# A first sampling stage rebuilt: float32 convolution in two row halves, offsets checked on the convolution's output, row weights kept in PSUM, constants on a second queue, other counts of idle matmuls

## Chip, cores and metric

The kernel runs on one core of a Trainium2 chip. The metric is the device time of one execution in microseconds (us), as the median of several executions. One further execution was profiled; all rows below come from that one.

## The reference, cut to what matters

The input x is 8 images of 64 channels and 16 x 16 pixels. Four blocks follow one another. Each block adds a mixer on a normalised x to x, and then a mixture of 8 expert networks on a normalised x. The change is in the first mixer, a deformable sampling with 8 heads of 8 channels and 9 taps:

```python
z       = layernorm(x)                       # over the 64 channels, eps 1e-6
v       = Wv @ z                             # 64 x 64, per pixel
offsets = conv3x3(z, off_w)                  # 144 channels: head, tap, (x, y)
aw      = sigmoid(conv3x3(z, attn_w))        # 72 channels: head, tap
xp, yp  = pixel + offset * 0.5 * 15 * 2 / 16 # position in pixels
sampled = bilinear(v, xp, yp)                # zero outside the image
out     = Wo @ sum_over_taps(aw * sampled)
x       = x + out
```

After it come: router, top 2 of 8 experts and gelu network (block 1), a mixer that is one matmul and the second expert network (block 2), a 7 x 7 attention with its expert network (block 3), and an involution with a gathered swiglu network (block 4).

## The kernel before, in words

**Layout.** Two halves of four images share the 128 partitions: 64 channels of images 0 to 3, then 64 channels of images 4 to 7. A tile X, XC, Z is 128 x 1024, worked in NB = 2 blocks of 512 columns; `half(t, hf)` is one set of 64 partitions, `blk(t, b)` one block. Each engine has its own instruction stream, written in order in one function; semaphores S[...] order them, and SP's stream issues nearly all DMAs.

**First layernorm.** PE multiplies X with a centring matrix (L874), ACT squares (L701), PE sums the squares into a [128, 8] variance per block (L879), DVE adds eps (L1224), POOL raises to -0.5 (L588), DVE spreads that out (L1238), PE transposes it back (L892), DVE multiplies (L1243, tile Z). In the first layernorm alone PE also runs 16 one-column matmuls for a bias of the second expert network (L885, tile L1W, with LN1 as the other operand), and DVE makes a rounded and a rest part of the convolution's weights (CWH L1389, CWL L1392). `idle_turns(n, bank)` issues n useless matmuls of 512 columns (L863); LN_TURNS = 2 stand in each layernorm, TURNS[0] = 18 after the sampling, TURNS[1] = 15 after the attention.

**Convolution.** Z is written with a border into ZP as a rounded part (ACT, L725) and a rest (DVE, L1399), stacked over 128 partitions. For each of 8 groups g (two chunks of 108 output channels, two halves, two blocks) PE adds up 9 taps times (CWH, CWL), 18 one-pass float32r matmuls (L979). ACT adds the bias and writes CO (L730). SP stores each chunk of CO in one DMA to conv_scratch (L486) and loads it back as OFF, one DMA for each head, with 16 rows (image, row half) of 27 x 128 per head (L489). Meanwhile v goes through a bordered tile to DRAM and back as windows SVW (L475, L479, 16 DMAs).

**Sampling.** Offsets are small, so bilinear sampling is a sum over 25 shifts (ny, nx) of hat(y - ny) * hat(x - nx) * aw times a shifted window of v. ACT computes sigmoid (L735) and the hats HYS, HXS, two ACTIVATEs each (L738, L740), in the order HY0, HX0 to HX4, HY1 to HY4; each is 128 x 1152. DVE multiplies each row hat with aw (L1444), then for each shift makes a product PRD (L1449, 1152 columns); PE sums its 9 taps in PSUM (L989); DVE multiplies the window with that (L1463, 1024 columns). 17 of the 25 results are summed by POOL into SACC (L634), the others by PE (L995); at the end DVE adds PE's sum (L1469).

DVE runs this with a lead of two: `weight(n + 2)` stands ahead of L1463 of shift n. PRD has three buffers and PSUM three banks.

**A second path for large offsets.** If the largest offset is over two pixels, a general loop runs instead. DVE finds the maximum over OFF (L1429), PE transposes it (L983), DVE reduces it and writes a flag (L1431, L1432). SP waits for the flag (far_known), then issues four DRAM to DRAM copies of expert weights (L503 to L506). DVE reads the flag into a register after the last sum (L1473). In the profiled run the general loop did not run.

**Back to x.** SP stores SACC to acc_scratch (L508) and loads it back in channel layout in two DMAs (L512); PE multiplies with Wo (L1001) and DVE adds to X (L1381). The second layernorm (L874 again), the router and the experts follow (L900, L921, L927). `hidden` in the experts (L921) multiplies the two 64-partition halves one after the other into two PSUM banks, in plain float32, as do L863, L874, L967, L989 and L1021.

## Time and profile before

| what | us |
|---|---|
| median of 3 executions | 827.54 (826.87 to 828.63) |
| the profiled execution, its own time | 824.18 |
| its span, first to last instruction | 822.4 |
| start to the last convolution matmul | 68.7 |
| end of the convolution to the end of sampling | 108.2 |
| end of sampling to the end of the second layernorm's centring | 17.1 |
| mean granted TensorE clock, share of full speed | 0.954 |

TensorE is busy in 86% of the span, VectorE in 58%, ScalarE and GpSimd in 35% each. These shares are means over stages with different limits. A float32 matmul shows as two MATMUL records, so 18 useless matmuls are x36.

### The profile page before, as it was taken

What the parts mean: (1) busy time and instruction counts of PE and PEld (TensorE: products, weight loads), DVE (VectorE), ACT (ScalarE), POOL (GpSimd) and SP (SyncE); (2) the same over time, 40 slices, a digit from 0 to 9 for tenths busy, and PEclk for the clock granted to TensorE, in tenths of its full rate; (3) what the DMA queues carried; (4) which work ended last, traced back from release to release, by engine and by line L of the source; (5) the groups of instructions that cost most, each with busy time, mean ns of one, the idle gap of its engine ahead of it and who ended that gap; (6) DMA issues with size and microseconds to landing.
All of it is one profiled execution on the core that took longest, in us unless ns stands there. A gap on an engine that the chain in (4) does not pass through costs nothing.

```text
span 822.4 us, 12085 instructions
## 1 busy us (share of the span) xinstructions
PE 709.7 (86%) x4195; PEld 396.3 (48%) x4195; DVE 478.3 (58%) x766; ACT 291.8 (35%) x524; POOL 290.3 (35%) x230
## 2 busy tenths in 40 slices
PE   5993679898999889997558999899956978999996
PEld 4562658754333343333323444433231445888884
DVE  2300899943555565544998994654674764444452
ACT  1111920001665235653653000356535032444440
POOL 5000166641000141122993992100110503666651
PEclk9997798999999999999998999999987979999999
DMA  8155320011000001000300001001100036777743
GB/s 212 49 118 94 133 98 1 1 27 26 18 27 21 14 0 27 22 26 3 110 28 2 1 0 51 8 19 29 33 0 1 0 106 218 245 238 236 237 138 83
DMA packets 41179, 55.48 MB, mean 67 GB/s; under 512 B 11248, under 2 KB 32368, under 8 KB 40912
## 3 DMA queue, kind: packets, MB, share of 16 engines
q1 hardware_dynamic: 35464, 50.19, 20.9%
q0 software_dynamic: 2496, 3.84, 1.4%
q10 hardware_dynamic: 3168, 0.79, 0.4%
q8 instruction: 30, 0.49, 0.2%
q14 instruction: 21, 0.17, 0.1%
HBM read 46.21 MB, written 13.31 MB: 72 GB/s over the span
## 4 chain that ended last, share of the span: by engine, by line
PE 58%; DVE 23%; DMA 6%; issue 4%; POOL 4%; ACT 4%; SPq 1%; DVEq 0%; POOLq 0%; ACTq 0%
PE ps L921 11%; PE ps L927 10%; PE ps L1148 7%; DVE ARENA L1553 5%; PE ps L979 5%; PE ps L1170 4%; PE ps L1061 3%; DVE ARENA L1585 3%; PE ps L863 3%; PE ps L915 2%; DVE ARENA L1449 2%; POOL RSTD L588 2%; PE ps L1137 2%; PE ps L1103 1%; DMA LN<-in_ln 1%
## 5 line engine op out<-in xcount | busy, mean ns | idle before, releaser
L701 ACT ACTIVATE SQ<-ps 128x512 f32<-128x512 f32 x16 | 9.6, 597 | 209.6 <-PE ps L874 209.6
L863 PE MATMUL ps<-CST 128*128 128x512 f32 x160 | 78.8, 642 | 0.0
L715 ACT ACTIVATE GELT<-ps,B 128x512 f32<-128x512 f32 x96 | 58.2, 688 | 34.1 <-PE ps L921 34.0
L1365 DVE SCALAR_TENSOR_TENSOR HWTT<-ps,B,HWTT 128x512 f32<-128x512 f32 x48 | 36.0, 750 | 56.2 <-PE ps L927 55.5
L588 POOL TENSOR_TENSOR RSTD<-VEPS,NEGHALF 128x8 f32<-128x8 f32 x16 | 27.1, 1708 | 110.3 <-DVE VEPS L1224 101.8
L921 PE MATMUL ps<-Z,EW 64*128 64x512 f32 x256 | 64.5, 622 | 0.0
L1148 PE MATMUL ps<-ARENA 64*128 64x128 f32 x468 | 62.4, 280 | 1.7 <-DMA ARENA<-w_rows 1.0
L1661 DVE TENSOR_TENSOR ARENA<-ARENA,ps 128x512 f32<-128x512 f32 x39 | 26.8, 687 | 60.1 <-ACT ARENA L845 58.3
L1148 PEld LDWEIGHTS ps<-ARENA 64*128 64x128 f32 x468 | 55.0, 187 | 4.6 <-ACT ARENA L828 2.0
L658 POOL TENSOR_TENSOR ARENA<-ARENA 128x1024 f32<-128x1024 f32 x21 | 50.5, 2406 | 18.0 <-DVE ARENA L1585 16.8
L1585 DVE TENSOR_TENSOR ARENA<-ARENA,ps 128x1024 f32<-128x1024 f32 x48 | 54.4, 1210 | 3.8 <-ACT ps L780 3.8
L684 POOL DMA_INDIRECT GZ<-z_rows,ROWS x39 | 37.9, 972 | 52.1 <-PE ps L1137 27.4
L634 POOL TENSOR_TENSOR ARENA<-ARENA,XC 128x1024 f32<-128x1024 f32 x8 | 25.8, 3227 | 79.5 <-DVE XC L1463 79.0
L1151 PE MATMUL ps<-ARENA 64*128 64x128 f32 x390 | 53.8, 282 | 0.0
L989 PE MATMUL ps<-ARENA,CST 128*128 128x128 f32 x306 | 41.7, 298 | 13.8 <-DVE ARENA L1449 13.4
L1361 DVE COPY HWTT<-ps 128x512 f32<-128x512 f32 x48 | 33.2, 692 | 34.4 <-PE ps L915 33.0
L863 PEld LDWEIGHTS ps<-CST 128*128 128x128 f32 x160 | 31.3, 203 | 38.1 <-issue 38.1
L1061 PE MATMUL ps<-ARENA,CST 128*128 128x512 f32 x108 | 48.8, 596 | 0.8 <-DVE ARENA L1585 0.8
L610 POOL CAST SELE<-SEL 128x128 fp32r (+1 forms) x24 | 7.3, 310 | 116.8 <-PE ps L915 114.9
L1553 DVE SCALAR_TENSOR_TENSOR ARENA<-ARENA,RPK,ps 128x512 f32<-128x512 f32 x65 | 43.7, 782 | 6.9 <-ACT ARENA L759 6.2
L989 PEld LDWEIGHTS ps<-ARENA,CST 128*128 128x128 f32 x306 | 39.2, 209 | 15.7 <-DVE ARENA L1449 15.6
L927 PE MATMUL ps<-GELT,EW 128*64 128x512 f32 x192 | 46.5, 605 | 0.0
(251 smaller groups left out, 1430.1 us busy)
## 6 DMA issues: line engine op xcount, KB each, us to landing
ARENA<-w_rows SPq DMA_DIRECT2D x39, 576.0 KB
EW<-in_experts SPq DMA_DIRECT2D x24, 128.5 KB, 2.1
w_rows<-in_swiglu SPq DMA_DIRECT2D x2, 1536.0 KB
z_rows<-ARENA SPq DMA_DIRECT2D x4, 512.0 KB, 4.5
ARENA<-v_scratch SPq DMA_DIRECT2D x32, 55.0 KB
conv_scratch<-ARENA SPq DMA_DIRECT2D x2, 864.0 KB
ARENA<-conv_scratch SPq DMA_DIRECT2D x8, 216.0 KB, 5.8
EW<-in_experts SPq DMA_DIRECT2D x24, 64.0 KB, 1.8
```

Of the source, the lines that this page charges most:

```text
L588: pool.tensor_tensor(RSTD[:, gs], VEPS[:, gs], NEGHALF[:, gs], ALU.pow).then_inc(S["ln_rstd"], 1)
L658: pool.tensor_tensor(OACC, OACC, POOL_RING[at % RING], ALU.add).then_inc(S["pvprod_used"], 1)
L715: act.activation(GEL[u % 8], PS[u % 4][:], ACT.Gelu, bias=B1[:, bass.ds(i * 8 + (m * 16 + (u // 8) * 2 + chunk), 1)]).then_inc(S["gelu_don ...
L863: nc.tensor.matmul(PS[bank][:], IDENT, CST[:, 0:BLK], start=True, stop=True, skip_group_check=True)
L921: nc.tensor.matmul(PS[2 * chunk + hf][:], half(w1, hf)[:, chunk * P:(chunk + 1) * P], half(blk(Z, b), hf), start=True, stop=True).then_inc ...
L927: mm = nc.tensor.matmul(PS[4 + b][hf * C:(hf + 1) * C, :], EW[slot][:, EW_W2 + chunk * C:EW_W2 + (chunk + 1) * C], GEL[4 * b + 2 * chunk + ...
L989: mm = nc.tensor.matmul(PS[n % 3][:, 0:HPIX], IDENT, PRD[n % 3][:, k * HPIX:(k + 1) * HPIX], start=(k == 0), stop=(k == TAPS - 1))
L1061: mm = nc.tensor.matmul(PS[6 + h][:], IDENT, PE_RING[at % RING][:, h * BLK:(h + 1) * BLK], start=(at == 0), stop=(at == len(PE_POS) - 1), ...
L1148: return nc.tensor.matmul(bank[:, col:col + P], w[0:C, chunk * P:(chunk + 1) * P], z[0:C], start=True, stop=True)
L1151: return nc.tensor.matmul(bank[:, col:col + P], w[C:P, chunk * P:(chunk + 1) * P], z[C:P], start=True, stop=True)
L1553: dve.scalar_tensor_tensor(score_products(t), keys, RPK[:, kk:kk + 1], PS[6 + t % 2][:].rearrange("p (a x) -> p a x", x=W // 2), ALU.add, ...
L1585: dve.tensor_tensor(dst.rearrange("p (c y x) -> p c y x", c=16, y=4), vw[:, :, ky:ky + 4, kx:kx + W], w_, ALU.mult).then_inc(S[ready], 1)
```

## The change

The edits are all in the first block, but for one count of idle matmuls in the third. The convolution runs in plain float32 on the two 64-partition halves instead of a rounded and a rest part on 128, and ACT and DVE write one bordered copy each. The one-column matmuls for the bias (L885) move behind the convolution. CST is loaded by ACT's queue; two matmuls on a zeroed tile stand at PE's start. CO is stored block by block. The largest offset is taken from CO, ahead of the wait for OFF. DVE computes the hat HY0, the other nine stay on ACT. The row weight (hat times aw) goes to PSUM (YW), where all products read it. POOL takes 16 sums, PE 9. The flag is read earlier. SACC is stored in its own order and loaded by 16 smaller DMAs on SP's and ACT's queues. TURNS[0] is 10 instead of 18, TURNS[1] is 11 instead of 15.

```diff
-POOL_SUMS = 17
+POOL_SUMS = 16
...
-        PS = [ctx.enter_context(nc.psum_tensor(f"ps{i}", [P, BLK], F32)) for i in range(8)]
+        PSA = ctx.enter_context(nc.psum_tensor("psall", [P, 8 * BLK], F32))
+        PS = [PSA[:, i * BLK:(i + 1) * BLK] for i in range(8)]
...
-        TURNS = (18, 15, 3, 7, 6, 9)
+        TURNS = (10, 11, 3, 7, 6, 9)
...
-        acc_d = nc.dram_tensor("acc_scratch", (C, N_IMG * PIX), F32).ap()
+        acc_d = nc.dram_tensor("acc_scratch", (P, HD * HPIX), F32).ap()
...
+        def comb_rows(hf, n):
+            return half(XC, hf)[:, n * HPIX:(n + 1) * HPIX]
+
+        def acc_rows(hf, n):
+            return dram(acc_d, (hf * 8 + n) * HD * HPIX, [[16 * HD * HPIX, HEADS], [HPIX, HD], [1, HPIX]])
... SP
-            sp.dma_start(CST[:], d["cst"][:, 0:int(C_END)]).then_inc(S["const_loaded"], 16)
...
-            sp.wait_ge(S["lnb_ready"], 1)
             for ch in range(2):
-                sp.wait_ge(S["co_done"], 4 * (ch + 1))
-                sp.dma_start(conv_d[ch * CCH:(ch + 1) * CCH, :], CO[:, ch, :]).then_inc(S["co_stored"], 16)
-                sp.wait_ge(S["co_stored"], 16 * (ch + 1))
+                for b in range(NB):
+                    sp.wait_ge(S["co_done"], 4 * ch + 2 * (b + 1))
+                    sp.dma_start(conv_d[ch * CCH:(ch + 1) * CCH, :].rearrange("c (h x) -> c h x", h=HALVES)[:, :, b * BLK:(b + 1) * BLK],
+                                 CO[:, ch, :].rearrange("c (h x) -> c h x", h=HALVES)[:, :, b * BLK:(b + 1) * BLK]).then_inc(
+                                     S["co_stored"], 16)
+                sp.wait_ge(S["co_stored"], 32 * (ch + 1))
...
-            sp.dma_start(dram(acc_d, 0, [[HD * HPIX, HEADS], [C * HPIX, 16], [1, HD * HPIX]]),
-                         SACC[:].rearrange("p c x -> p (c x)")).then_inc(S["acc_stored"], 16)
+            sp.dma_start(acc_d, SACC[:].rearrange("p c x -> p (c x)")).then_inc(S["acc_stored"], 16)
             sp.wait_ge(S["acc_stored"], 16)
-            for hf in range(HALVES):
-                sp.dma_start(half(XC, hf).rearrange("p (n x) -> p n x", x=HPIX),
-                             dram(acc_d, hf * C * COLS, [[HPIX, C], [C * HPIX, 8], [1, HPIX]])).then_inc(S["comb_loaded"], 16)
+            for n in range(8):
+                sp.dma_start(comb_rows(0, n), acc_rows(0, n)).then_inc(S[f"comb_loaded{n // 4}"], 16)
... ACT
+            act.dma_start(CST[:], d["cst"][:, 0:int(C_END)]).then_inc(S["const_loaded"], 16)
             layernorm(0)
...
+            act.wait_ge(S["far_in"], 1)
-            for xy, hats, n in [(1, HYS, 0)] + [(0, HXS, n) for n in range(len(DISP))] + [(1, HYS, n) for n in range(1, len(DISP))]:
+            for xy, hats, n in [(0, HXS, n) for n in range(len(DISP))] + [(1, HYS, n) for n in range(1, len(DISP))]:
...
+            act.wait_ge(S["acc_stored"], 16)
+            for n in range(8):
+                act.dma_start(comb_rows(1, n), acc_rows(1, n)).then_inc(S[f"comb_loaded{n // 4}"], 16)
... PE
+                    pe.wait_ge(S["setup_done"], 2)
+                    for _ in range(2):
+                        nc.tensor.matmul(PS[7][:], KVQ[:, 0:P], KVQ[:, 0:BLK], start=True, stop=True, skip_group_check=True)
                     pe.wait_ge(S["x_loaded"], 32)
...
+            for g in range(0, 8, 2):
+                chunk, b = g // 4, g // 2 % 2
...
                 for tap in range(TAPS):
+                    for hf in range(HALVES):
...
+                        mm = nc.tensor.matmul(PS[(g + hf) % 4][0:CCH, :], half(CW, hf)[:, o:o + CCH], win, start=(tap == 0),
+                                              stop=(tap == TAPS - 1))
...
+            pe.wait_ge(S["l1w_loaded"], 32)
+            for n in range(E * HCH):
+                mm = nc.tensor.matmul(PS[5][:, n:n + 1], L1W[:, n * P:(n + 1) * P], LN1[0:C, n // HCH:n // HCH + 1], start=True, stop=True)
+            mm.then_inc(S["lnb_ready"], 1)
...
-            pe.wait_ge(S["comb_loaded"], 32)
-            for b in range(NB):
+            for b in range(NB):
+                pe.wait_ge(S[f"comb_loaded{b}"], 128)
                 nc.tensor.matmul(PS[b][:], BD[:, P:2 * P], blk(XC, b), start=True, stop=True).then_inc(S["mix_ready"], 1)
... DVE
+            for n in range(2):
+                dve.wait_ge(S["co_done"], 4 * (n + 1))
+                ch.mark(dve.tensor_reduce(FAR[0:CCH, n:n + 1], CO[:, n, :], AX.X, ALU.max, apply_absolute_value=True))
...
             dve.wait_ge(S["off_loaded"], 16 * HEADS)
-            dve.tensor_reduce(FAR[:, 0:1], OFF[:, 0:2 * TAPS, :], AX.XY, ALU.max, apply_absolute_value=True).then_inc(S["far_in"], 1)
...
+            first = HYS[:, 0, :]
+            ch.link(dve.tensor_scalar(first, OFF[:, TAPS:2 * TAPS, :].rearrange("p a b -> p (a b)"), PX,
+                                      CST[:, C_DISP:C_DISP + 1], ALU.mult, ALU.add))
+            ch.link(dve.scalar_tensor_tensor(first, first, -1.0, first, ALU.mult, ALU.min))
+            ch.link(dve.tensor_scalar(first, first, 1.0, 0.0, ALU.add, ALU.max))
...
+            YW = PSA[:, 3 * BLK:3 * BLK + TAPS * HPIX]
...
-                    ch.link(dve.tensor_tensor(HYS[:, ny, :], HYS[:, ny, :], aw, ALU.mult))
+                    ch.link(dve.tensor_tensor(YW, HYS[:, ny, :], aw, ALU.mult))
...
-                dve.tensor_tensor(PRD[n % 3], HYS[:, ny, :], HXS[:, nx, :], ALU.mult).then_inc(S["prd_ready"], 1)
+                dve.tensor_tensor(PRD[n % 3], YW, HXS[:, nx, :], ALU.mult).then_inc(S["prd_ready"], 1)
```

## Rows read from the trace of the kernel before

**Rows 1.** The chain of waits in order of time: start us, us, what.

```profile
15.49 6.99 PE ps L885 x32
...
31.26 37.43 PE ps L979 x144
...
69.42 4.66 DMA conv_scratch<-ARENA
...
75.48 7.17 DMA ARENA<-conv_scratch
...
178.08 6.08 DMA acc_scratch<-ARENA
...
498.97 12.88 PE ps L863 x30
```

**Rows 2.** Timeline, 0 to 32 us: start us, us, engine, line, operation, tiles, count.

```profile
7.28 3.75 PE L874 MATMUL ps<-X,CST 128*128 128x512 f32 x4 [7.28 <-DMA CST<-in_cst]
...
10.82 3.41 PE L879 MATMUL ps<-CST,SQ 128*128 128x2 f32 x16
...
22.40 3.78 PE L863 MATMUL ps<-CST 128*128 128x512 f32 x4
```

**Rows 3.** Window at the start: us, busy by engine, PEclk, DMA share, GB/s.

```profile
3.00:4.00 1.00, 0.00 (x0) 0.00 (x0) 0.00 (x0) 0.00 (x0) 1.00 (x3) 1.00 0.98 266
```

**Rows 4.** Timeline of the sixth layernorm and the transfers ahead of it.

```profile
501.80 0.33 SPq L531 DMA_DIRECT2D o_scratch<-ARENA  x1
...
504.43 2.62 SPq L534 DMA_DIRECT2D SQ<-o_scratch  x4
...
509.11 0.69 DVE L1599 TENSOR_TENSOR X<-X,SQ 128x512 f32<-128x512 f32 x1 [0.46 <-DMA SQ<-o_scratch]
511.68 1.88 PE L874 MATMUL ps<-X,CST 128*128 128x512 f32 x4
...
515.13 3.25 POOL L588 TENSOR_TENSOR RSTD<-VEPS,NEGHALF 128x8 f32<-128x8 f32 x2 [16.00 <-DVE VEPS L1224]
```

**Rows 5.** PE in the timeline, 104 to 215 us, and one row of the chain (L1021).

```profile
131.45 4.18 PE L989 MATMUL ps<-ARENA,CST 128*128 128x128 f32 x36
135.47 1.88 PE L995 MATMUL ps<-SQ,CST 128*128 128x512 f32 x4
...
172.56 15.61 PE L863 MATMUL ps<-CST 128*128 128x512 f32 x36
...
191.95 1.98 PE L874 MATMUL ps<-X,CST 128*128 128x512 f32 x4 [0.78 <-DVE X L1381]
...
213.57 1.99 PE L921 MATMUL ps<-Z,EW 64*128 64x512 f32 x8
...
383.31 3.45 PE ps L1021 x8
```

**Rows 6.** DVE in the timeline of the sampling.

```profile
94.50 1.22 DVE L1463 TENSOR_TENSOR ARENA<-ARENA,ps 128x1024 f32<-128x1024 f32 x1
95.63 1.35 DVE L1449 TENSOR_TENSOR ARENA<-ARENA 128x1152 f32<-128x1152 f32 x1
96.90 1.21 DVE L1463 TENSOR_TENSOR XC<-ARENA,ps 128x1024 f32<-128x1024 f32 x1
...
119.37 3.38 DVE L1449 TENSOR_TENSOR ARENA<-ARENA 128x1152 f32<-128x1152 f32 x1
...
175.56 1.28 DVE L1469 TENSOR_TENSOR ARENA<-ARENA,ps 128x512 f32<-128x512 f32 x2 [3.55 <-POOL ARENA L634]
```

**Rows 7.** The sampling's three stretches as windows; columns as in Rows 3.

```profile
82.64:94.50 11.86, 4.84 (x22) 4.55 (x23) 8.32 (x8) 11.67 (x11) 0.00 (x0) 0.50 0.24 85
94.50:172.01 77.51, 67.19 (x462) 56.87 (x462) 76.60 (x52) 12.59 (x11) 48.15 (x15) 0.96 0.13 49
172.01:176.86 4.85, 4.85 (x13) 2.10 (x12) 1.29 (x3) 0.00 (x0) 3.44 (x2) 1.00 0.00 0
```

**Rows 8.** L1463 by tile: count, shortest/median/longest ns, first and last start us.

```profile
L1463 DVE TENSOR_TENSOR Z<-ARENA,ps x8: 1206/1207/1222, 104.1 to 170.8; 128x1024 f32<-128x1024 f32 x8
```

More of the change, by code:

```diff
@@ L211, in program @@
         GAIN = sb("GAIN", [P, 2])
-        CWH = sb("CWH", [P, TAPS * CONV_OUT], F32R)
-        CWL = sb("CWL", [P, TAPS * CONV_OUT], F32R)
+        CW = sb("CW", [P, TAPS * CONV_OUT])
+        L1W = sb("L1W", [C, E * HID])
         CB = sb("CB", [CCH, 2])
-        ZP = [sb(f"ZP{hf}", [P, HIMG * P18 * P18], F32R) for hf in range(HALVES)]
+        ZP = sb("ZP", [P, HIMG * P18 * P18])
         FAR = sb("FAR", [P, 2])
@@ L409, in img, with zp_in @@
             return blk(t, b).rearrange("c (n y x) -> c n y x", n=2, y=H)
-        def zp_in(hf, b, part):
-            v = half(ZP[hf], part).rearrange("c (n y x) -> c n y x", n=HIMG, y=P18)
+        def zp_in(b):
+            v = ZP.rearrange("c (n y x) -> c n y x", n=HIMG, y=P18)
             return v[:, 2 * b:2 * b + 2, 1:1 + H, 1:1 + W]
@@ L576, in _ @@
             pool.memset(NEGHALF[:], -0.5).then_inc(S["setup_done"], 1)
+            pool.memset(KVQ[:], 0.0).then_inc(S["setup_done"], 1)
             pool.memset(VPADT, 0.0).then_inc(S["setup_done"], 1)
             pool.memset(WTS[:].bitcast(F32), 0.0).then_inc(S["setup_done"], 1)
-            pool.memset(KVQ[:], 0.0).then_inc(S["setup_done"], 1)
-            for hf in range(HALVES):
-                pool.memset(ZP[hf][:].bitcast(F32), 0.0).then_inc(S["setup_done"], 1)
-            pool.wait_ge(S["setup_done"], 6)
+            pool.memset(ZP[:], 0.0).then_inc(S["setup_done"], 1)
+            pool.wait_ge(S["setup_done"], 5)
             def layernorm(i):
@@ L717, in experts @@
                                            S["gelu_done"], 1)
+            act.dma_start(CST[:], d["cst"][:, 0:int(C_END)]).then_inc(S["const_loaded"], 16)
             layernorm(0)
-            act.wait_ge(S["setup_done"], 6)
-            for b in range(NB):
-                act.wait_ge(S["z_ready"], b + 1)
-                for hf in range(HALVES):
-                    act.activation(zp_in(hf, b, hf), img(half(Z, hf), b), ACT.Copy).then_inc(S["zp_hi"], 1)
+            act.wait_ge(S["setup_done"], 5)
+            act.wait_ge(S["z_ready"], 1)
+            act.activation(zp_in(0), img(Z, 0), ACT.Copy).then_inc(S["zp_ready"], 1)
             act.wait_ge(S["mix_loaded"], 48)
@@ L880, in layernorm @@
                     mm.then_inc(S["ln_var"], 1)
-                if i == 0:
-                    pe.wait_ge(S["l1w_loaded"], 32)
-                    for n in range(E * HCH):
-                        mm = nc.tensor.matmul(PS[5][:, n:n + 1], L1W[:, n * P:(n + 1) * P], LN1[0:C, n // HCH:n // HCH + 1], start=True, stop=True)
-                    mm.then_inc(S["lnb_ready"], 1)
                 idle_turns(LN_TURNS, 7)
@@ L996, in _ @@
                                               stop=(n - 2 == PE_SHIFTS[-1]))
+                        if b == 0 and n - 2 == PE_SHIFTS[-1]:
+                            mm.then_inc(S["smp_used"], 1)
                     mm.then_inc(S["smp_used"], 1)
             idle_turns(TURNS[0], 4)
-            pe.wait_ge(S["comb_loaded"], 32)
             for b in range(NB):
+                pe.wait_ge(S[f"comb_loaded{b}"], 128)
                 nc.tensor.matmul(PS[b][:], BD[:, P:2 * P], blk(XC, b), start=True, stop=True).then_inc(S["mix_ready"], 1)
@@ L1386, in _ @@
             centre(0)
-            raw = ARENA[:, 0:TAPS * CONV_OUT]
-            dve.wait_ge(S["conv_w_loaded"], 16)
-            dve.tensor_copy(CWH[:], raw).then_inc(S["conv_w_ready"], 1)
             variance(0, 1e-6)
-            dve.wait_ge(S["conv_w_ready"], 1)
-            dve.tensor_tensor(CWL[:], raw, CWH[:].bitcast(F32), ALU.subtract).then_inc(S["conv_w_ready"], 1)
             normalise(0)
+            dve.wait_ge(S["setup_done"], 5)
             dve.wait_ge(S["z_ready"], 2)
-            for b in range(NB):
-                for hf in range(HALVES):
-                    dve.wait_ge(S["zp_hi"], 2 * b + hf + 1)
-                    dve.tensor_tensor(zp_in(hf, b, 1 - hf), img(half(Z, hf), b), zp_in(hf, b, hf).bitcast(F32),
-                                      ALU.subtract).then_inc(S["zp_ready"], 1)
-            dve.wait_ge(S["setup_done"], 6)
+            dve.wait_ge(S["zp_ready"], 1)
+            dve.tensor_copy(zp_in(1), img(Z, 1)).then_inc(S["zp_ready"], 1)
             vp = VPADT.rearrange("c (n y x) -> c n y x", n=HIMG, y=SPH)
```

62 lines of the change are left out of this document (32 added, 30 removed).

## The prediction

> **What bounds the kernel now.** I read the chain of waits first, then the timeline of its first 215 us, windows over single stretches, and at last the attention's end, where the other count of idle matmuls is changed. The reader is to see that the block's chain passes from engine to engine. At the start PE's order sets it: L885 runs from 15.49 to 22.47 [rows 1], and everything behind it on PE waits. Then comes the convolution with 37.43 us, then a store and a load, from 69.42 to 82.65 [rows 1]. Then ACT's hats: ten whole ACTIVATEs fill 11.67 of 11.86 us, a pair of them 2.33 us [rows 7]. From 94.50 to 172.01 us DVE is busy for 76.60 of 77.51 us [rows 7]. After that a store and a load of SACC lie on the chain [rows 1], and near 500 us PE works off 15 idle matmuls, 12.88 us, while X was complete at 509.80 [rows 1, 4].
>
> The sum is made against the profiled execution's own time, 824.18 us, span 822.4. The median, 827.54, is 0.4% above it; I take the saving from the median.
>
> **Start to convolution.** L885 goes, the casts of weights go, and Z is copied once for each block instead of split. What must still come first is X and CST. CST's move to ACT's queue I cost at nothing: from 3 us on the transfers already fill the DMA engines, share 0.98 [rows 3], so L874 starts at about 7.0 instead of 7.28. The Trainium skill, "DMA: Bandwidth & Descriptors" (Issuing engines are not separate DMA queues), says that transfers from several engines run on the same 16 DMA engines and that a second queue saves only issue time. By that rule the sum below stays as it is; if the second queue brought bandwidth of its own, the 1.2 us that CST's 0.31 MB (128 x 607 float32) take at 266 GB/s [rows 3] would go, and the sum would be 783.8.
>
> The clock is the unknown. L874 took 3.75 us for four records, 0.94 each, and the idle turns at 22.40 the same [rows 2], where 36 such records later took 15.61 us, 0.43 each [rows 5]: the start ran at the lower level, 1.2 GHz. The two matmuls on zeros have nearly all the time up to 7.0 to themselves. If they lift the clock, L874 takes 1.88 us as later [rows 4] and L879 half of its 3.41 [rows 2]; POOL begins when one block is through both, at about 9.9, and its two powers, 3.25 us in a row [rows 4], end at 13.2. If they don't, L874 and L879 end at 13.9 and the two idle turns behind them, four records of 0.86 [rows 2], at 17.4. From there to the convolution it was 5.1 us (26.18 to 31.26 [rows 1, 2]); I estimate 1.5 of them for the second copies of the split, and 0.8 less again where the first block's transposes lie under POOL's second power. So the convolution starts at 16.0 or at 21.0. The rows don't decide; I take the middle, 18.5 instead of 31.26.
>
> **Convolution.** 144 one-pass matmuls of 0.26 us become 72 float32 ones on 64 partitions. The experts' `hidden` is the nearest row: four such matmuls, both halves in turn into two banks, in 1.99 us with entry and exit [rows 5], 0.50 each, while one on 128 partitions takes 15.61/18 = 0.87 [rows 5]. So the halves run side by side: 36 pairs at 0.87 are 31.2 us, at `hidden`'s own rate 35.8. I take 31.2, as 18 matmuls follow without entry and exit. The windows' short rows cost nothing in float32: L1021 reads such rows at 3.45/8 = 0.43 a record [rows 5]. The end moves from 68.69 to 49.7, -19.0.
>
> **To OFF.** Both last groups end together, so ACT has one bias more, +0.7 (the 0.73 between convolution and store [rows 1]). The last store is half as large: between 2.6 us (o_scratch, 501.80 to 504.43 [rows 4]) and the 4.66 of before; I take 3.4. The eight loads are unchanged. Together -0.5. The maximum over CO, twice 2048 columns at the rate of L1449, 2 x 2.3 us [rows 6], behind L885's 3.5 (half of 6.99 [rows 1]) and a little more on PE and DVE, ends some 9.5 us after the convolution and OFF lands 13.4 after it (1.4 + 3.4 + the 8.6 from 74.08 to 82.65 [rows 1]), so it is covered by that transfer; without the cover it would cost the excess alone. It also lets SP's copies of expert weights start while OFF still flows; they are queued behind it, and I cost this at nothing (bound +2).
>
> **Hats.** ACT makes one pair less ahead of the first sum, DVE makes HY0 meanwhile in three instructions of at most 1.35 us each (L1449's length [rows 6]), covered by sigmoid and HX0 on ACT (3.5 us). From OFF to the first L1463 it takes 9.65 instead of 11.86 us, -2.2.
>
> **The 25 shifts.** A free L1463 advances DVE by 1.13 us and a free L1449 by 1.27 [rows 6]. 25 of the one, 22 of the other and 4 row weights at 1.4 are 61.9 us; the stretch took 77.51 [rows 7]. The 15.6 us between are row weights and products stretched to as much as 3.38 us [rows 6] while POOL adds; L1463, with one operand in PSUM, is not stretched: eight that feed POOL take 1.21 to 1.22 us [rows 8]. With YW in PSUM the products are of that kind. The four row weights stay exposed: between 0 and 4.1 us, I take 2.5. Now PE is close: three shifts are 3 x 2.01 + 1.72 = 7.75 us [rows 5], DVE's 7.2 + 0.8 for row weights. I add 1.5 us of waits, which gives 65.9, -11.6; bounds 62 and 72 (half of the stretching stays).
>
> **To the end of sampling.** POOL's last sums go; the end is L995 of shift 24 (1.88 [rows 5]) and a DVE addition of 0.7: 2.8 instead of 4.85 [rows 7], -2.0.
>
> **Back to x.** From the last addition (176.84 [rows 6]) to the end of L874 (193.93 [rows 5]) it was 17.1 us. Now: 0.2 to the store's issue instead of 1.2 (178.08 [rows 1]), as the flag is read under the wait for PE; the store 2.6, since SACC goes out in its own order as o_scratch does [rows 4] instead of 6.08 scattered [rows 1] (bounds 2.6 and 6.1); eight issues for each queue at 0.65, where four for each queue had landed by 509.11, 4.7 us after the first issue [rows 4], so the second four by 7.3; L1001 of block 1 and L874, 2.7. That is 12.8, -4.3. The 10 idle matmuls, 8.7 us, last until the first four have landed and leave PE about 1 us idle ahead of block 1, so the clock is held.
>
> **The attention's end.** 11 idle matmuls end 3.4 us earlier; but the second block of X is complete at 509.80 [rows 4], and its L874 then starts at once instead of at 512.7: -2.85.
>
> Sum: -19.0 - 0.5 - 2.2 - 11.6 - 2.0 - 4.3 - 2.85 = -42.5, to 781.7 for the profiled time and 785.0 for the median.
>
> **The rivals.**
> - *The halves take turns on PE.* Then 72 x 0.87 = 62.6 us, 31.4 more: 816. Against it: `hidden` at 0.50 each [rows 5]. Chance 0.05.
> - *The products stay stretched,* because POOL's adds, not the operand's place, set DVE's pace. The 11.6 us come back: 797. For it: nothing but that the product's other operand and its output stay where they were; against it: L1463, which differs from it only in the PSUM operand. 0.13.
> - *The store of SACC stays at 6.08 us,* and the 10 idle matmuls no longer reach the landing, so that L1001, L874 and L879 run at the lower level (each doubled, 3 us): 3.5 + 3 = 6.5, to 791. 0.13.
> - *The other side: DVE's products in PSUM.* If each product takes the worst row's 3.38 us [rows 6] instead of 1.35, for instance because PE writes its sums into PSUM at the same time, 25 x 2.03 = 51 us are added: 835, slower. It decides from 42.5/25 = 1.7 us more for each product. L1463, which reads PSUM under the same PE work at 1.22 us, speaks against it. 0.02.
> - *The gain is eaten by waits that I don't see,* within 0.2% of no change: 0.01.
>
> **How the numbers follow.** My forecast has 0.66, its own range 777 to 794: 2.5 us each way from the clock at the start, up to 4.6 from the convolution's rate, 4 to 6 from the shifts. The two rivals at 791 and 797 lie within 776 to 800, which leaves out the serial halves, the slower case, and tails of the forecast, about 0.15. About 0.2% of the time, 1.7 us, is what a measurement can tell from no change. Faster 0.97, same 0.01, slower 0.02.
>
> **What would show it.** Convolution starting between 16 and 21 us and 31 us long; records of its two halves starting in pairs; products of 1.35 us while POOL runs, POOL's adds shorter than the 3.2 of before (48.15/15 [rows 7]); the first shift under 10 us after OFF; the store of SACC near 2.6 us; at most 2 us of idle PE ahead of L1001; X's second block met by L874 at once near the attention's end. The forecast is wrong if the convolution takes 36 us or more, if products over 2 us stay frequent, or if PE rather than DVE paces the shifts by more than 4 us.

## The result and the profile after

| | before | changed |
|---|---|---|
| first measurement, median | 828.01 us (4 executions, 826.87 to 828.63) | 789.41 us (4, 785.02 to 792.51) |
| second measurement, median | 827.22 us (11, 824.57 to 832.24) | 789.12 us (6, 783.44 to 798.84) |
| ratio, 95% interval | | 0.9531 [0.9471, 0.9592] and 0.9538 [0.9504, 0.9572] |
| the profiled execution, its own time and span | 824.18 and 822.4 us | 792.51 and 790.7 us |

The kernel is 38 us faster, 4.6%; 785.0 was forecast. (One execution of the second measurement, 798.84 us, counts as slow and is left out of its ratio.) The other executions of the changed kernel spread by 1% and mostly follow their mean granted clock (783.4 us at 0.955, 791.5 at 0.945). So what an edit of 1 to 3 us does is read below from its stage in the profiles, and not from the medians.

The chain of waits of the changed kernel, up to the second layernorm (start us, us, what):

```profile
21.20 31.16 PE psall L985 x144
...
53.62 5.90 DMA conv_scratch<-ARENA
60.92 8.88 DMA ARENA<-conv_scratch
...
146.27 3.75 DMA acc_scratch<-ARENA
...
155.91 2.28 DMA XC<-acc_scratch
158.24 2.08 PE psall L1014 x2
160.31 2.38 PE psall L885 x4
```

Set against [rows 1]: L885 of before is gone from the front (it is L991 now, and L885 is the centring), the convolution takes 31.2 instead of 37.4 us. But the store of the convolution takes 5.90 us for half the bytes that took 4.66, and the second layernorm's L885 begins with the clock at its lower level, 1.2 GHz (at half from 158.1 to 161.5 us). The same stretch cut into stages, as windows (us, busy us of PE, PEld, DVE, ACT and POOL with instructions, PEclk, DMA share, GB/s): store of the convolution to OFF's landing, then, behind 10.0 us of hats, the shifts from the first L1484 (L1463 before) on, the end of sampling, back to x.

```profile
53.62:69.81 16.19, 2.48 (x21) 2.13 (x20) 5.08 (x6) 1.28 (x1) 0.00 (x0) 0.56 0.83 128
...
79.83:143.05 63.22, 62.45 (x464) 54.25 (x462) 62.12 (x51) 12.08 (x11) 37.56 (x15) 1.00 0.10 35
143.05:145.96 2.91, 2.91 (x9) 1.36 (x8) 1.38 (x3) 0.00 (x0) 0.00 (x0) 1.00 0.00 0
145.96:162.67 16.71, 13.42 (x29) 5.32 (x27) 1.56 (x3) 0.60 (x1) 0.00 (x0) 0.90 0.20 64
```

The last three answer to 77.51, 4.85 and 17.1 us of before [rows 5 to 7]. The shifts gave most, and there DVE (62.1 of 63.2 us) and PE (62.5) are now both full. What became of DVE's and POOL's instructions in them shows in the groups by line and shape (count, busy us, mean ns, idle time before them):

```profile
L1470 DVE TENSOR_TENSOR ARENA<-psall,ARENA 128x1152 f32<-128x1152 f32 x15 | 20.3, 1350 | 0.1
...
L1465 DVE TENSOR_TENSOR psall<-ARENA 128x1152 f32<-128x1152 f32 x4 | 5.7, 1432 | 0.0
```

```profile
L638 POOL TENSOR_TENSOR ARENA<-ARENA,XC 128x1024 f32<-128x1024 f32 x8 | 20.0, 2497 | 64.2 <-DVE XC L1484 63.7
```

No product (L1470) is stretched any more: the longest of the 25 takes 1.36 us, where it was 3.39 before. POOL's sums take 2.5 us on average instead of 3.2 [rows 7].

By the end of the second layernorm's L885 the profile is 31.3 us ahead of before, at the end of the kernel 31.7. The second profile of the same kernel (below) is 37.6 and 40.7 us ahead. Of the 6.3 us between the two at L885, 4.6 are the clock at the start and 1.2 the way to OFF.

### The profile page after: what moved, and what is told of

Same layout as the page of the kernel before. It is cut to its first block, busy times and chain, and to the rows that moved or that the text cites. A ratio compares the mean times of both kernels' runs of the same rounds, so it can differ in the third digit from the quotient of the medians.

```text
span 790.7 us, 12062 instructions
## 1 busy us (share of the span) xinstructions
PE 692.5 (88%) x4179; PEld 376.7 (48%) x4179; DVE 464.1 (59%) x766; ACT 287.2 (36%) x519; POOL 273.9 (35%) x228
## 3 DMA queue, kind: packets, MB, share of 16 engines
q10 hardware_dynamic: 3888, 1.36, 0.8%
## 4 chain that ended last, share of the span: by engine, by line
PE 54%; DVE 26%; issue 6%; DMA 6%; POOL 4%; ACT 2%; ACTq 1%; SPq 0%; DVEq 0%; POOLq 0%
PE psall L926 11%; PE psall L932 11%; PE psall L1161 7%; DVE ARENA L1573 6%; DVE ARENA L1605 4%; PE psall L985 4%; PE psall L1183 4%; PE psall L920 2%; POOL ARENA L662 2%; PE psall L1150 2%; DVE ARENA L1470 2%; POOL RSTD L592 2%; PE psall L885 2%; PE psall L1000 1%; PE psall L871 1%
## 5 line engine op out<-in xcount | busy, mean ns | idle before, releaser
L719 ACT ACTIVATE GELT<-psall,B 128x512 f32<-128x512 f32 x96 | 58.1, 688 | 33.7 <-PE psall L926 33.6
L871 PE MATMUL psall<-CST 128*128 128x512 f32 x136 | 69.0, 653 | 0.0
L926 PE MATMUL psall<-Z,EW 64*128 64x512 f32 x256 | 66.0, 635 | 0.0
L1161 PE MATMUL psall<-ARENA 64*128 64x128 f32 x468 | 62.4, 280 | 2.1 <-DMA ARENA<-w_rows 1.3
L1161 PEld LDWEIGHTS psall<-ARENA 64*128 64x128 f32 x468 | 55.0, 187 | 5.0 <-ACT ARENA L836 2.5
L662 POOL TENSOR_TENSOR ARENA<-ARENA 128x1024 f32<-128x1024 f32 x21 | 50.5, 2405 | 18.6 <-DVE ARENA L1605 17.2
L1605 DVE TENSOR_TENSOR ARENA<-ARENA,psall 128x1024 f32<-128x1024 f32 x48 | 54.4, 1206 | 3.8 <-ACT psall L788 3.8
L1164 PE MATMUL psall<-ARENA 64*128 64x128 f32 x390 | 53.8, 282 | 0.0
L1000 PE MATMUL psall<-ARENA,CST 128*128 128x128 f32 x306 | 38.5, 285 | 15.4 <-DVE ARENA L1470 15.3
L1074 PE MATMUL psall<-ARENA,CST 128*128 128x512 f32 x108 | 48.9, 597 | 0.9 <-DVE ARENA L1605 0.8
L1573 DVE SCALAR_TENSOR_TENSOR ARENA<-ARENA,RPK,psall 128x512 f32<-128x512 f32 x65 | 43.6, 776 | 6.2 <-ACT ARENA L767 6.2
L932 PE MATMUL psall<-GELT,EW 128*64 128x512 f32 x192 | 46.5, 605 | 0.0
L1164 PEld LDWEIGHTS psall<-ARENA 64*128 64x128 f32 x390 | 46.3, 187 | 0.0
L1000 PEld LDWEIGHTS psall<-ARENA,CST 128*128 128x128 f32 x306 | 37.0, 200 | 16.4 <-DVE ARENA L1470 16.3
```

The costliest lines, as they stand in the source:

```text
L662: pool.tensor_tensor(OACC, OACC, POOL_RING[at % RING], ALU.add).then_inc(S["pvprod_used"], 1)
L719: act.activation(GEL[u % 8], PS[u % 4][:], ACT.Gelu, bias=B1[:, bass.ds(i * 8 + (m * 16 + (u // 8) * 2 + chunk), 1)]).then_inc(S["gelu_don ...
L871: nc.tensor.matmul(PS[bank][:], IDENT, CST[:, 0:BLK], start=True, stop=True, skip_group_check=True)
L926: nc.tensor.matmul(PS[2 * chunk + hf][:], half(w1, hf)[:, chunk * P:(chunk + 1) * P], half(blk(Z, b), hf), start=True, stop=True).then_inc ...
L932: mm = nc.tensor.matmul(PS[4 + b][hf * C:(hf + 1) * C, :], EW[slot][:, EW_W2 + chunk * C:EW_W2 + (chunk + 1) * C], GEL[4 * b + 2 * chunk + ...
L1000: mm = nc.tensor.matmul(PS[n % 3][:, 0:HPIX], IDENT, PRD[n % 3][:, k * HPIX:(k + 1) * HPIX], start=(k == 0), stop=(k == TAPS - 1))
```

## Experiments

Stages are given in us; "OFF" is the time from the last convolution matmul to OFF's landing (17.5 in the first profile, 16.3 in the second), "return" that from the last addition to the end of L885 (16.7 and 16.5).

**The unaltered kernel again, no matmuls on zeros, five of them.** Three kernels ask what the clock does at the start.

> The changed kernel unaltered. Its four executions so far lie at 785.0 and 786.3, and twice at 792.5 us; the profiled one (792.5) has the clock at full for 4.5 to 7.9 us, at half until 18.1, and starts the convolution at 21.1 us. Theory: the executions differ by whether TensorE's clock is held over the idle stretch between the two matmuls on zeros and the arrival of X (then the convolution starts near 16 us, and the execution takes about 786), so that this run again shows both values and little between. Rival: the two values are noise spread over the kernel; then times fill the gap between 786 and 792.

> Without the two matmuls on zeros. Theory (they decide the clock at the start): the first matmul is L885 on X, the clock is at half there, L885 takes 3.75 us as in the kernel before instead of 3.19, the convolution starts at 21 to 22 us and all executions lie near 792 or 793 us. Rival (they do nothing; the clock comes from elsewhere): times as of the unaltered kernel, some at 785.

```diff
-                    for _ in range(2):
-                        nc.tensor.matmul(PS[7][:], KVQ[:, 0:P], KVQ[:, 0:BLK], start=True, stop=True, skip_group_check=True)
```

> Five matmuls on zeros instead of two: two at 1.7 us each and three at 0.87 end at 7.6 us, 0.35 behind the arrival of X at 7.24, so no idle stretch is left ahead of L885. Theory: the clock is held, L885 takes 1.9 us, the four records of the idle turns 1.7, the convolution starts at 16 to 16.5 us, and all executions lie near 786 us. Rival: the clock falls at 7.9 us although TensorE is busy; then the convolution starts at 21.4 us and the time is 793.

```diff
-                    for _ in range(2):
+                    for _ in range(5):
```

PE's timeline at the start, first in the first profile of the changed kernel, then in its second, then without the matmuls on zeros (start us, us, line, tiles, count, idle time before and its releaser):

```profile
1.57 3.41 PE L877 MATMUL psall<-KVQ 128*128 128x512 f32 x4 [1.57 <-POOL KVQ L582]
...
7.24 3.19 PE L885 MATMUL psall<-X,CST 128*128 128x512 f32 x4 [2.27 <-DMA X<-in_x]
...
10.22 3.41 PE L890 MATMUL psall<-CST,SQ 128*128 128x2 f32 x16
```

```profile
6.41 1.98 PE L885 MATMUL psall<-X,CST 128*128 128x512 f32 x4 [1.28 <-DMA X<-in_x]
8.23 1.94 PE L890 MATMUL psall<-CST,SQ 128*128 128x2 f32 x16
...
16.53 6.70 PE L985 MATMUL psall<-ZP,CW 64*108 64x512 f32 x30
```

```profile
6.86 3.75 PE L883 MATMUL psall<-X,CST 128*128 128x512 f32 x4 [6.86 <-DMA X<-in_x]
...
22.07 1.11 PE L983 MATMUL psall<-ZP,CW 64*108 64x512 f32 x4
```

The same program started the convolution at 21.1 us in one execution and at 16.5 in the next: where PE idled 2.27 us behind the zeros, L890 ran at 1.2 GHz, where it idled 1.28 us, at 2.4 GHz. Of the eight profiles with two matmuls on zeros, six have L885 at 2.4 GHz (1.98 us), behind idle stretches of 1.25 to 1.89 us, and start the convolution at 16.5 to 17.3. But in one of the kernels below (whole chunks) L885's place takes 3.65 us behind a stretch of 1.48, and the convolution starts at 18.6; so the length of the stretch alone does not decide, and what does is not shown. Without the zeros the first rows all ran at 1.2 GHz (L883 3.75 us) and the convolution began at 22.1. With five, L885 came late (8.37 us, as the zeros ended after X) and the convolution began at 18.4 with the clock held. So the clock moves this stage by some 5 us, but 22.1 without the zeros is still 9.2 us ahead of before; what the moved bias matmuls [rows 1] and the single copies of weights and of Z give of that, no run shows apart. For the whole time the theory falls: the second measurement has not two values with a gap between, but 783.4, 787.0, 787.8, 790.4 and 791.5 us; without zeros it is 789.78 us (786.18 to 795.24), with five 788.95 (784.89 to 793.37). The clock falls in some ten later places too, at other instants in each profile, and these 5 us drown in it.

**Fourteen idle turns behind the sampling instead of ten.**

```diff
-        TURNS = (10, 11, 3, 7, 6, 9)
+        TURNS = (14, 11, 3, 7, 6, 9)
```

> TURNS[0] = 14 instead of 10: the idle turns end 3.5 us later, at 157.3 instead of 153.8 us, between the landings of SACC's two halves (155.5 and 158.2), so the two gaps of 1.7 and 1.6 us on TensorE go. Theory: the clock no longer falls at 158.1; the second L1014 takes 0.9 instead of 2.1 us, L885 1.9 instead of 2.6, so the kernel ends 1.5 to 2 us earlier (if nothing later takes it back). Rival: the loads alone set this stretch and the clock falls anyway; then the time is that of the unaltered kernel, or up to 1 us longer.

PE's timeline in the changed kernel, then with fourteen:

```profile
145.07 8.75 PE L871 MATMUL psall<-CST 128*128 128x512 f32 x20
155.48 1.13 PE L1014 MATMUL psall<-XC,BD 128*128 128x512 f32 x2 [1.67 <-DMA XC<-acc_scratch]
...
158.24 2.08 PE L1014 MATMUL psall<-XC,BD 128*128 128x512 f32 x2 [1.63 <-DMA XC<-acc_scratch]
160.10 2.57 PE L885 MATMUL psall<-X,CST 128*128 128x512 f32 x4
```

```profile
141.92 12.18 PE L871 MATMUL psall<-CST 128*128 128x512 f32 x28
153.94 2.09 PE L1014 MATMUL psall<-XC,BD 128*128 128x512 f32 x4
155.86 2.07 PE L885 MATMUL psall<-X,CST 128*128 128x512 f32 x4
```

After two idle gaps of 1.67 and 1.63 us the second L1014 takes 2.08 us, nearly twice the first's 1.13; with no gap both take 2.09 together and the return is 15.1 us instead of 16.7, as the theory had it. The time, 791.41 us, ratio 0.9567 [0.9537, 0.9597], doesn't show it: in that profile the next fall of the clock lasted from 166.2 to 173.0 us, twice as long as that from 171.7 to 175.1 in the changed kernel, so that what the clock gave back here it took there.

**The row weight back in SBUF.**

```diff
-                    ch.link(dve.tensor_tensor(YW, HYS[:, ny, :], aw, ALU.mult))
+                    ch.link(dve.tensor_tensor(HYS[:, ny, :], HYS[:, ny, :], aw, ALU.mult))
...
-                dve.tensor_tensor(PRD[n % 3], YW, HXS[:, nx, :], ALU.mult).then_inc(S["prd_ready"], 1)
+                dve.tensor_tensor(PRD[n % 3], HYS[:, ny, :], HXS[:, nx, :], ALU.mult).then_inc(S["prd_ready"], 1)
```

> The row weight goes back to SBUF (in place of its hat), from where the products read it; all else as in the changed kernel. Theory (an operand in PSUM keeps VectorE's products from being stretched by GpSimd's adds): products of 2.4 to 3.4 us return while GpSimd adds, GpSimd's adds take 2.4 to 3.2 us, the 25 shifts take 72 to 77 us instead of 63, and the time rises from 789 to 798 to 803 us. Rival (the shorter stretch comes from the other counts of sums, 16 and 9, or from waits that went): the shifts stay within 63 to 66 us and the time within 788 to 792.

The groups of this kernel in the shifts (DVE, then POOL), and the window from the first L1484 to the last addition:

```profile
L1470 DVE TENSOR_TENSOR ARENA<-ARENA 128x1152 f32<-128x1152 f32 x15 | 28.5, 1897 | 0.1
...
L1465 DVE TENSOR_TENSOR ARENA<-ARENA 128x1152 f32<-128x1152 f32 x4 | 8.5, 2132 | 0.0
```

```profile
L638 POOL TENSOR_TENSOR ARENA<-ARENA,XC 128x1024 f32<-128x1024 f32 x8 | 25.8, 3228 | 62.6 <-DVE XC L1484 62.1
```

```profile
75.57:156.78 81.21, 69.84 (x471) 58.58 (x471) 78.77 (x53) 11.98 (x11) 49.25 (x15) 0.97 0.08 28
```

81.2 us instead of 66.1, and 804.63 us, ratio 0.9698 [0.963, 0.9766]. One operand's place makes 15 us; before, the same window took 82.4 (77.51 + 4.85 [rows 7]), so the other counts of sums and the early flag are worth about 1. When both operands of the product lie in SBUF, whichever of the two begins second is stretched: here each of the ten products that begin while a sum runs takes 2.38 to 3.39 us, and each of the eight sums that begin while a product runs takes 3.35 instead of 2.36. In the changed kernel the ten products that begin while a sum runs take 1.35 or 1.36, two of them with 2.2 us of the sum still to come, and the sums that begin while a product runs take 2.36 to 2.39. Where two operands still lie in SBUF, in the row weight (L1465), the changed kernel shows the same: POOL's sum that begins just behind its start takes 3.35 us.

```profile
99.25 1.42 DVE L1465 TENSOR_TENSOR psall<-ARENA 128x1152 f32<-128x1152 f32 x1
```

```profile
97.08 2.36 POOL L638 TENSOR_TENSOR ARENA<-ARENA,Z 128x1024 f32<-128x1024 f32 x1 [2.35 <-DVE Z L1484]
99.53 3.35 POOL L638 TENSOR_TENSOR ARENA<-ARENA,XC 128x1024 f32<-128x1024 f32 x1
```

The Trainium skill, "SBUF — State Buffer" (Who interferes with whom), says that a VectorE instruction with two inputs in SBUF contends with a GpSimd instruction that reads SBUF, that one with a single SBUF input does not, outside two-port modes, which `tensor_tensor` does not have, and that the order of issue decides who waits. These runs agree with all three.

**SACC scattered by one store and back by two loads, as before.**

```diff
-            sp.dma_start(acc_d, SACC[:].rearrange("p c x -> p (c x)")).then_inc(S["acc_stored"], 16)
+            sp.dma_start(dram(acc_d, 0, [[HD * HPIX, HEADS], [C * HPIX, 16], [1, HD * HPIX]]),
+                         SACC[:].rearrange("p c x -> p (c x)")).then_inc(S["acc_stored"], 16)
...
-            for n in range(8):
-                sp.dma_start(comb_rows(0, n), acc_rows(0, n)).then_inc(S[f"comb_loaded{n // 4}"], 16)
+            for hf in range(HALVES):
+                sp.dma_start(half(XC, hf).rearrange("p (n x) -> p n x", x=HPIX),
+                             dram(acc_d, hf * C * COLS, [[HPIX, C], [C * HPIX, 8], [1, HPIX]])).then_inc(S["comb_loaded0"], 16)
...
```

> SACC goes out scattered by one DMA and comes back by two, as in the kernel before; the rest as changed. From the last addition to the end of the second layernorm's L885 the changed kernel took 16.7 and 16.5 us in its two profiles, the kernel before 17.1. Theory (the store in order saves 2.3 us, but the sixteen small loads take 8.1 us where two took about 7, so that only some 1 us is left of the rebuilding): store 6.1, loads 7, stretch 17 to 18.5 us, time 0 to 2 us above the changed kernel. Rival (sixteen loads on two queues are the quicker way, and the gain is eaten by TensorE's clock): stretch 19 us or more.

The chain of this kernel, a window in its loads, and a window in the sixteen loads of the changed kernel:

```profile
141.77 5.93 DMA acc_scratch<-ARENA
...
148.47 4.08 DMA XC<-acc_scratch
```

```profile
149.50:151.00 1.50, 0.00 (x0) 0.00 (x0) 0.00 (x0) 0.00 (x0) 0.00 (x0) 1.00 1.00 259
```

```profile
152.00:154.00 2.00, 1.82 (x5) 0.51 (x3) 0.00 (x0) 0.00 (x0) 0.00 (x0) 1.00 0.29 82
```

The return is 17.7 us (141.46 to 159.19), within what the theory gave; the time, 790.11 us, ratio 0.9543 [0.9468, 0.9618], is that of the changed kernel. But the "about 7" for two loads in my expectation was wrong: they land 4.8 us after the first issue (147.72 to 152.55), at up to 259 GB/s, where the sixteen, at 82 GB/s, need 8.2. The sixteen are bound by their issue, some 0.7 us each on either queue, while the DMA engines are busy for 29% of the window; the run with four loads below bears this out. The store in order saved 2.2 us, and the sixteen loads gave back 3.4. That the return is longer here all the same comes from PE's idle gap of 3.28 us ahead of L1013: L1013 and L884 behind it run in part at the lower clock and take 6.6 us, where the same work took 4.0 in the run with fourteen turns.

**Each chunk of CO in one DMA; the copies of expert weights late.** Two kernels ask why store and loads between the convolution and OFF are slower than before.

```diff
-                for b in range(NB):
-                    sp.wait_ge(S["co_done"], 4 * ch + 2 * (b + 1))
...
+                sp.wait_ge(S["co_done"], 4 * (ch + 1))
+                sp.dma_start(conv_d[ch * CCH:(ch + 1) * CCH, :], CO[:, ch, :]).then_inc(S["co_stored"], 16)
```

> Each chunk of CO goes out in one DMA behind its fourth bias, as before, instead of in two by blocks. The last store of the changed kernel took 5.9 and 5.1 us for half the bytes that took 4.66 before. Theory (its pieces of 2 KB, 216 of them, cost more than 108 of 8 KB, so the halving of the bytes buys nothing): the store takes 4.5 to 5 us, 0.1 to 1.4 us less. Rival (it is slowed by the loads of the first chunk, which still run): the store of twice the bytes takes 6 us or more.

```diff
+            sp.wait_ge(S["off_loaded"], 16 * HEADS)
             sp.wait_ge(S["far_known"], 1)
```

> SP waits for all of OFF before it issues the four DRAM to DRAM copies of expert weights; the rest as changed. Theory (the copies, which the early flag lets in while OFF still flows, slow its last loads): the four last loads of OFF take 8.6 us as in the kernel before, instead of 10.3 and 9.9, the first L1484 comes 1.3 to 1.7 us earlier after the convolution; the copies end later, which the 63 us of shifts hide. Rival (the loads are slower for another reason, such as the order in which CO was stored): they stay at 10 us.

The chain of the kernel with whole chunks, then of that with late copies:

```profile
51.10 5.66 DMA conv_scratch<-ARENA
```

```profile
49.25 5.86 DMA conv_scratch<-ARENA
...
56.51 9.46 DMA ARENA<-conv_scratch
```

Neither of my theories held. The whole chunk takes 5.66 us, less than the half chunk's 5.90 and more than before; the loads take 10.9 us (55.12 to 65.97) with no copy in flight. Times: 792.38 us, 0.9544 [0.9473, 0.9615], and 787.4 us, 0.9504 [0.9443, 0.9565]; neither can be told from the changed kernel's. Both causes stayed open; three of the four runs that follow bear on them.

**The kernel before with TURNS[1] = 11 alone.**

```diff
-        TURNS = (18, 15, 3, 7, 6, 9)
+        TURNS = (18, 11, 3, 7, 6, 9)
```

> The kernel before with TURNS[1] = 11 instead of 15 alone. First question: theory (PE's queue of idle matmuls ends 3.4 us earlier, and X's second block is there) gives 2.8 to 3.4 us less at the attention's end, so about 824.5 us where the kernel before takes 827 to 829; rival (the clock falls ahead of L874 and takes it back): 827 or more. Second question: in the profile of before the four last loads of OFF took 8.6 us at 122 to 135 GB/s, and the store of a chunk 4.66; in six profiles of changed kernels the loads took 9.9 to 11.1 and the store 5.1 to 5.9, whatever else was undone. Theory (the slower transfers belong to the run or chip of a profile): here the loads take 9.8 us or more as well. Rival (they belong to the changed program): 8.6 us and 4.7 here.

825.54 us against 828.41, ratio 0.9976 [0.9947, 1.0005]: the 2.9 us that the theory gives, but not clear of noise, as the interval just reaches 1. The stage shows it better: DVE completes X, and L874 starts behind it at once.

```profile
511.65 0.69 DVE L1599 TENSOR_TENSOR X<-X,SQ 128x512 f32<-128x512 f32 x1 [0.69 <-DMA SQ<-o_scratch]
...
512.40 1.12 PE L874 MATMUL ps<-X,CST 128*128 128x512 f32 x2 [0.26 <-DVE X L1599]
```

From the issue of SQ's loads to the end of L874 it takes 6.6 us here and in the changed kernel, 9.1 before. For the second question, the DMA issues of this kernel, then of the unaltered changed kernel (KB each, median us from issue to landing):

```profile
z_rows<-ARENA SPq DMA_DIRECT2D x4, 512.0 KB, 4.5
...
ARENA<-conv_scratch SPq DMA_DIRECT2D x8, 216.0 KB, 6.0
```

```profile
z_rows<-ARENA SPq DMA_DIRECT2D x4, 512.0 KB, 5.4
...
ARENA<-conv_scratch SPq DMA_DIRECT2D x8, 216.0 KB, 6.7
```

The rival holds: the slower transfers belong to the changed program, and not only between the convolution and OFF. The stores of z_rows, 470 us behind the change and untouched by it, are 20% slower as well (5.4 against 4.5 us).

**The convolution's halves one after the other.**

```diff
                 for tap in range(TAPS):
                     for hf in range(HALVES):
```
becomes
```diff
                 for hf in range(HALVES):
                     for tap in range(TAPS):
```

> The changed kernel with the two 64-partition halves of each convolution group one after the other (nine taps of one half, then nine of the other) instead of in turn tap by tap. Theory (two float32 matmuls on different halves of the partitions run side by side only when they stand next to each other in PE's order): 72 matmuls at 0.87 us, the convolution takes up to 62 us instead of 31.2, and the time rises by 27 to 31 us to about 818. Rival (a matmul on 64 partitions costs half by itself, whatever stands next to it): 31 to 33 us and 789.

PE's timeline at its start, and the chain behind it:

```profile
17.21 13.32 PE L985 MATMUL psall<-ZP,CW 64*108 64x512 f32 x36
```

```profile
68.70 3.81 DMA conv_scratch<-ARENA
```

The convolution takes 50.7 us, between both theories, and the time is 804.81 us, 0.9757 [0.9702, 0.9811]. 18 matmuls take 12.7 us (a quarter of 50.7), where tap by tap they take 7.8 and one behind the other 18 x 0.87 = 15.7. The two halves do run side by side, but only where PE has them next to each other. The records' starts show it: tap by tap they come in pairs, 0.01 us apart; here they come 0.43 us apart, and only at a change of half do some four of the new half start within 0.1 us of one of the old, which gains some 1.5 us each time. This run also gives the store alone: here the loads of the first chunk had landed at 59.3 us, and half a chunk went out in 3.81 us. In the other kernels they were still in flight when the store began (landing 2.3 us behind its issue in the first profile, 1.5 in the second, whose store took 5.06).

**Four larger loads of SACC, four matmuls on zeros, eleven idle turns.**

```diff
-        acc_d = nc.dram_tensor("acc_scratch", (P, HD * HPIX), F32).ap()
+        PITCH = (C + 8) * HPIX
+        acc_d = nc.dram_tensor("acc_scratch", (16, PITCH), F32).ap()
...
-            for n in range(8):
-                sp.dma_start(comb_rows(0, n), acc_rows(0, n)).then_inc(S[f"comb_loaded{n // 4}"], 16)
+            for b in range(NB):
+                sp.dma_start(comb_rows(0, b), acc_rows(0, b)).then_inc(S[f"comb_loaded{b}"], 16)
...
```

> The changed kernel with SACC's return put otherwise: stored scattered again, but with rows 36 KB apart in DRAM instead of 32, and loaded by four DMAs of 128 KB, one for each half and block, on the two queues, in place of sixteen of 32 KB; four matmuls on zeros instead of two and eleven idle matmuls instead of ten. Theory (the sixteen loads are bound by their issue, 0.6 to 0.7 us each at 85 GB/s, where two large ones ran at up to 272): the loads land 4 to 5 us after their issue instead of 8.1. The store: 3.7 us if the distance of 32 KB between neighbouring rows made the scattered one slow, 5.9 us if scattering itself does. From the last addition to the end of L885: 11 to 12.5 us in the first case, 13 to 14.5 in the second, instead of 16.5; the time 783 to 786 us. Rival (the loads are bound by DRAM or by landing, not by issue): the stretch stays at 16 us or more, the time at 788 to 790.

```profile
142.33 5.95 DMA acc_scratch<-ARENA
...
148.30 3.39 DMA XC<-acc_scratch
```

The second case of the theory: the first block's loads land 3.4 us after their issue, the second's 4.4, where the sixteen took 8.2, and the return is 13.7 us, 2.8 less. The distance of 36 KB does nothing for the store, and why scattering makes it slow stays open. The three edits act together here; the part of the loads is read from the stage. The time, 789.73 us (781.71 to 790.61), 0.9531 [0.9487, 0.9575], again shows less than the stage.

**The same, with ARENA moved by 160 bytes.**

```diff
-        FAR = sb("FAR", [P, 2])
+        FAR = sb("FAR", [P, 42])
```

> The kernel with four loads of SACC and one more edit: 160 bytes of padding per partition ahead of ARENA in SBUF. In the kernel before, ARENA begins at byte 106496 of a partition (a multiple of 512); the changed kernel dropped and added tiles ahead of it, so that it begins at 101728, 32 bytes past a multiple of 64; with the padding it begins at 101888, again a multiple of 512. Theory (the transfers to and from ARENA in pieces of 512 bytes became slower because their places in SBUF no longer fall on such a multiple): the four last loads of OFF land 8.6 to 9.0 us after the first issue, as in the two profiles of kernels with the old address, instead of 9.9 to 11.1; the stores of z_rows, far behind the change, take 4.5 us again instead of 5.4; the time falls by 2 to 4 us against the 789.7 of the same kernel without padding. Rival (the address has nothing to do with it): loads of 10 us and z_rows at 5.4 us, the time as without padding.

DMA issues and chain of this kernel:

```profile
z_rows<-ARENA SPq DMA_DIRECT2D x4, 512.0 KB, 4.5
...
ARENA<-conv_scratch SPq DMA_DIRECT2D x8, 216.0 KB, 5.8
```

```profile
55.77 7.11 DMA ARENA<-conv_scratch
```

The theory holds: the loads land 8.5 us after the first issue (10.8 without padding), z_rows is at 4.5 again, OFF takes 13.9 us instead of 16.8. The store is quicker too, 4.1 us instead of 4.7: the first chunk's loads now land 0.3 us behind its issue, without padding 1.3. The time is 784.28 us (783.83 to 785.17 in six executions), ratio 0.949 [0.9452, 0.9528], the lowest of all kernels here. That is 5.4 us below the median without padding, more than the 2 to 4 expected, but the intervals of the two kernels overlap; against the changed kernel at 0.9538 it is some 4 us, and there too the intervals overlap a little. So the stages show the effect, and the medians only agree with it. The chip is not the cause: the kernel before with eleven turns and the one with four loads ran on the same chip and have z_rows at 4.5 and 5.4, and every profile of a changed kernel without the padding has 5.4. The edit changes no instruction: CWH, CWL and a second ZP had 25920 bytes per partition ahead of ARENA, CW, L1W and one ZP have 21152, and this shift of 4768 bytes put ARENA 96 bytes past a multiple of 256. The Trainium skill, "DMA: Bandwidth & Descriptors" (How a descriptor splits into AXI transactions), says that a transaction starts at a multiple of 256 bytes, so that the first one of a descriptor which doesn't start there begins at the multiple below, and the bytes ahead are fetched without use. By that rule a piece of 512 bytes that begins 96 bytes past a multiple takes 19 beats of 32 bytes instead of 16, an estimate of 1.19 times. The trace agrees for the stores of z_rows, which read such pieces from SBUF: 5.4 against 4.5 us is 1.20. OFF's loads, which write them, rise by more: 10.8 against 8.5 is 1.27. Whether 32, 64 or 256 bytes is the step that counts was not tried.

## Why the prediction came out, step by step

The forecast was 4.4 us below the first median and 4.1 below the second, well within its range, but this closeness is in part luck: errors of both signs cancel (start and way to OFF, shifts, way back). Its point for the end of the second layernorm's L885 is 154.3 us (193.93 less the 39.6 of its first six terms); the two profiles have 162.7 and 156.3.

- *Start to convolution.* Both branches exist: 21.1 and 16.5 us against 21.0 and 16.0; the middle, 18.5, was met by neither (+2.6, -2.0). Of the eight profiles with two matmuls on zeros, six lie at 16.5 to 17.3, so the branch with the lifted clock is the usual one; the middle was a hedge. CST's second queue brought no bandwidth, as foreseen from [rows 3]: from 3 to 7 us the DMA engines moved 265 and 298 GB/s in the two profiles, 294 before. The rule of the Trainium skill, "DMA: Bandwidth & Descriptors" (Issuing engines are not separate DMA queues), agrees with these rows. L885 waited for X until 7.24 and 6.41 us, where L874 had waited for CST until 7.28.
- *Convolution.* 31.2 us, as forecast, in each of the profiles with the halves interleaved; the records start in pairs.
- *To OFF.* The step that failed: 17.5 and 16.3 us against 13.4. The loads, "unchanged", took 10.3 and 9.9 instead of 8.6, because the change moved ARENA in SBUF; that was nowhere in my sum. The store, sized at 3.4, took 5.9 and 5.1, because the shorter convolution brings it upon the first chunk's loads, which in the kernel before had landed 5 us ahead of it: with 2.3 us of overlap it takes 5.9, with 1.5 us 5.1, alone 3.8. The moved tile has a part in this as well, since it makes those loads late: with the tile back on a multiple of 512 and the convolution as short, the overlap is 0.3 us, the store takes 4.1, and the whole step 13.9. The copies, which I had bounded at +2, cost nothing that shows.
- *Hats.* 10.0 and 9.7 against 9.65. No run undoes DVE's part in them or the earlier flag's; this is read from the stage alone.
- *The 25 shifts* and *the end of sampling.* Together 66.1 against 68.7. The mechanism was right, as the run with the row weight in SBUF shows; I had 2.5 us for row weights and 1.5 for waits, and DVE waits for only 1.1 of the 63.2 us.
- *Back to x.* Mis-sized: 16.7 and 16.5 against 12.8. The store took 3.75 instead of 2.6, the sixteen loads 8.2 instead of 7.3, and the two idle gaps of 1.6 us, where I expected one of 1, cost the clock that I had called held: 4.5 us for L1014's second block and L885 instead of 2.7. The old form of the loads takes 4.8, and 5.0 in the kernel before. Why SACC in its own order takes 3.75 where o_scratch takes 2.6 stays open.
- *The attention's end.* 2.6 us by the stage, 2.9 by the run with that edit alone, against 2.85.

Of the rivals, halves that take turns and stretched products did not come; but the experiments show their prices, 15 us for the operand's place and 19.6 for the order of the halves, so that a forecast without the rows behind these two steps would have been far off. The rival of the store and the lost clock came true in part, with 1.2 us of its 3.5 for the store and some 1.7 of its 3 for the clock.

## What to carry over

When GpSimd adds beside VectorE, put one operand of VectorE's long products in PSUM: 15 us here for one changed name. When tiles are added or dropped, look at where the tiles behind them begin, and compare the times of untouched transfers (here z_rows) between two profiles first. Loads split so small that their issue bounds them lose what a better store gains; and when a stage is shortened, ask which transfer of the stage before now runs into the next one.
